# Layer norm's negated mean and variance plus epsilon on GpSimd instead of VectorE, in a two-block transformer

### Which function is being tuned?

```python
def _layernorm(x, axis=-1, eps=1e-05):
    m = jnp.mean(x, axis=axis, keepdims=True)
    v = jnp.var(x, axis=axis, keepdims=True)
    return (x - m) / jnp.sqrt(v + eps)

def reference(x, ...):                       # x: (16, 512, 128) float32
    x = x + _L0_attn_ref(_layernorm(x, axis=-1), ...)
    x = x + _L0_ffn_ref(_layernorm(x, axis=-1), ...)
    x = x + _L1_attn_ref(_layernorm(x, axis=-1), ...)
    x = x + _L1_ffn_ref(_layernorm(x, axis=-1), ...)
    return x

# _L0_attn_ref, 16 heads of 8
    scores = jax.nn.softmax(jnp.einsum('bhse,bhte->bhst', q, k) * scale, axis=-1)
    att = jnp.einsum('bhst,bhte->bhse', scores, v)
    return att @ wo.T + bo
# _L0_ffn_ref, hidden 384
    h = jax.nn.silu(gate) * up
    return jnp.einsum('bsh,dh->bsd', h, wd)
# _L1_attn_ref: the same attention with RMS norm of q and k
    q = rms_norm(q, qn_w)
    k = rms_norm(k, kn_w)
# _L1_ffn_ref: a linear layer plus gated low-rank terms of 8 experts
    gating = jax.nn.softmax(logits, axis=-1).astype(jnp.bfloat16)
    lora_out = jnp.einsum('bsr,erd,bse->bsd', mid, lora_B, gating.astype(jnp.float32))
    return result + lora_out * SCALING
```

### Which lines change?

The two instructions of `factors_in` leave VectorE's queue and stand at the head of `norm_factors` in GpSimd's, where they wait for the moments. Each is now written with two operations (times -1 plus 0; times 1 plus epsilon). The entries of `factors_in` in VectorE's table go; GpSimd's table is as it was.

```diff
--- before.py
+++ after.py
@@ -60,11 +60,11 @@
           "M2": {"tv1a": 19, "tv1b": 19, "part0_q1": 15, "part0_k1": 19},
           "E": {"xn3a": 31, "xn3b": 38, "gexp": 50}}
 DVE_AT = {"A": {"inv0": 43, "inv1": 72},
-          "S0": {"st0a": 19, "st0b": 27, "mo0": 34, "fa0": 39},
+          "S0": {"st0a": 19, "st0b": 27, "mo0": 34},
           "V0": {"tv0a": 16, "tv0b": 16},
           "M1": {"add0": 20, "st1": 20, "mo1": 20, "gm0": 31, "gm1": 33, "gm2": 38, "down": 46, "st2": 46,
                 "mo2": 47, "nw0": 58, "nw1": 61, "nw2": 65, "nw3": 66, "nw4": 66},
-          "E": {"add1": 23, "st3a": 23, "st3b": 26, "mo3": 27, "fa3": 28, "ro0": 45, "ro1": 47, "ro2": 48,
+          "E": {"add1": 23, "st3a": 23, "st3b": 26, "mo3": 27, "ro0": 45, "ro1": 47, "ro2": 48,
                 "ga0": 54, "ga1": 56, "ga2": 61, "fin": 70}}
 POOL_AT = {"A": {"no0": 55, "no1": 79},
            "S0": {"nf0": 49},
@@ -591,6 +591,9 @@
 
             def norm_factors(k, b):
 
+                pool.wait_ge(mv_done[k], b + 1)
+                pool.tensor_scalar(neg_mean[k][:, :], mv[k][:, :, 0], -1.0, 0.0, ALU.mult, ALU.add)
+                pool.tensor_scalar(vpe[k][:, :], mv[k][:, :, 1], 1.0, LN_EPS, ALU.mult, ALU.add).then_inc(var_ready[k], 1)
                 pool.wait_ge(var_ready[k], b + 1)
                 pool.tensor_tensor(rstd[k][:, :], vpe[k][:, :], half_neg[:, :], ALU.pow).then_inc(rstd_ready[k], 1)
                 pool.wait_ge(rstd_ready[k], b + 1)
@@ -957,13 +960,6 @@
                     last = dve.bn_aggr(mv[k][:, t, :], bn[k][:, t, :])
                 last.then_inc(mv_done[k], 1)
 
-            def factors_in(k, b):
-
-                dve.wait_ge(mv_done[k], b + 1)
-                dve.tensor_scalar(neg_mean[k][:, :], mv[k][:, :, 0], -1.0, None, ALU.mult)
-                dve.tensor_scalar(vpe[k][:, :], mv[k][:, :, 1], LN_EPS, None, ALU.add).then_inc(var_ready[k], 1)
-
-
             def max_tile(l, b, n):
 
                 g = unit(l, b, n)
@@ -1079,7 +1075,6 @@
             dve.wait_ge(x_loaded, 16)
             stats(0, x_in, 0)
             moments(0, 0)
-            factors_in(0, 0)
             dve.wait_ge(first_loaded["q"], 32)
             dve.tensor_scalar(bq_scaled[:, :], qk_bias[:, 0:1], QK_SCALE, None, ALU.mult).then_inc(bq_ready, 1)
             place_weights()
@@ -1088,7 +1083,6 @@
             dve.wait_ge(x_loaded, 32)
             stats(0, x_in, 1)
             moments(0, 1)
-            factors_in(0, 1)
             for t in TIMES:
                 a = max_at(t)
                 if a is not None:
@@ -1123,9 +1117,6 @@
                 b = at(DVE_DUE, "mo3", t)
                 if b is not None:
                     moments(3, b)
-                b = at(DVE_DUE, "fa3", t)
-                if b is not None:
-                    factors_in(3, b)
                 for link in range(3):
                     b = at(DVE_DUE, f"ro{link}", t)
                     if b is not None:
@@ -1147,9 +1138,6 @@
                 b = at(DVE_DUE, "mo0", t)
                 if b is not None:
                     moments(0, b)
-                b = at(DVE_DUE, "fa0", t)
-                if b is not None:
-                    factors_in(0, b)
                 b = at(DVE_DUE, "add0", t)
                 if b is not None:
                     project_add(0, x1, b)
@@ -1160,7 +1148,6 @@
                 b = at(DVE_DUE, "mo1", t)
                 if b is not None:
                     moments(1, b)
-                    factors_in(1, b)
                 for c in range(NH):
                     b = at(DVE_DUE, f"gm{c}", t)
                     if b is not None:
@@ -1175,7 +1162,6 @@
                 b = at(DVE_DUE, "mo2", t)
                 if b is not None:
                     moments(2, b)
-                    factors_in(2, b)
 
 
         @block.tensor
```

### What does the profiler show before the change?

How to read it: one execution, slowest core, us unless ns; L and a number is a source line. 1 busy time by engine, 2 the same in 40 slices (tenths; PEclk the granted TensorE clock), 3 DMA queues, 4 the chain that set the end, 5 groups by cost and what they waited for, 6 DMA issues and landing times.

```text
span 1795.3 us, 32451 instructions
## 1 busy us (share of the span) xinstructions
PE 1684.5 (94%) x10962; PEld 633.9 (35%) x10962; DVE 1543.6 (86%) x3347; ACT 1415.8 (79%) x2922; POOL 586.6 (33%) x840
## 2 busy tenths in 40 slices
PE   5999999999999999999999999999999999999995
PEld 2233333434333343333334333343433334334333
DVE  4988899898898989889898989989899898887981
ACT  2778788787978878787887988878797887777872
POOL 4224234151423324233242423415142332423311
PEclk8899999999999999999999999999999999999996
DMA  5232414223142322404232140422314142122310
GB/s 121 67 85 71 116 38 120 68 83 104 32 121 55 121 61 73 114 27 129 58 114 66 56 128 24 120 71 79 104 32 120 55 121 55 46 59 78 87 36 25
DMA packets 164024, 140.97 MB, mean 79 GB/s; under 512 B 40778, under 2 KB 145428, under 8 KB 163860
## 3 DMA queue, kind: packets, MB, share of 16 engines
q1 hardware_dynamic: 162084, 137.92, 27.6%
q10 hardware_dynamic: 1776, 0.98, 0.2%
HBM read 76.99 MB, written 55.57 MB: 74 GB/s over the span
## 4 chain that ended last, share of the span: by engine, by line
PE 62%; DVE 29%; issue 3%; ACT 2%; DMA 2%; SPq 1%; POOL 1%; DVEq 0%; ACTq 0%; POOLq 0%
DVE neg_max L973 20%; PE ps L1252 19%; PE ps L1237 14%; PE ps L1227 8%; PE ps L1273 7%; PE ps L1184 5%; PE ps L1266 3%; PE ps L1317 3%; DVE bn L949 2%; PE ps L1278 2%; DVE x L1010 2%; PE ps L1323 2%; DVE neg_high L979 1%; ACT probs L742 1%; DVE mv L957 1%
## 5 line engine op out<-in xcount | busy, mean ns | idle before, releaser
L973 DVE TENSOR_REDUCE neg_max<-ps 128x1 f32<-128x512 f32 x2048 | 1299.8, 682 | 100.2 <-PE ps L1227 91.1
L742 ACT ACTIVATE probs<-ps 128x512 f32<-128x512 f32 x2048 | 1093.3, 600 | 232.7 <-PE ps L1237 230.4
L1227 PE MATMUL ps<-k_stack,q_stack 48*128 48x512 bf16 x2048 | 679.1, 388 | 42.9 <-DVE neg_max L973 31.9
L1237 PE MATMUL ps<-q_stack,k_stack 50*128 50x512 bf16 x2048 | 632.1, 383 | 7.6 <-ACT probs L742 3.1
L1252 PE MATMUL ps<-probs,v_aug 128*32 128x512 f32 x4096 | 548.5, 608 | 0.7 <-ACT o_raw L718 0.7
L1237 PEld LDWEIGHTS ps<-q_stack,k_stack 50*128 50x128 bf16 x2048 | 148.1, 94 | 530.0 <-ACT probs L742 249.4
L1227 PEld LDWEIGHTS ps<-k_stack,q_stack 48*128 48x128 bf16 x2048 | 153.4, 93 | 227.4 <-DVE neg_max L973 202.1
L595 POOL TENSOR_TENSOR rstd<-vpe,half_neg 128x4 f32<-128x4 f32 x64 | 64.5, 1009 | 351.6 <-DVE vpe L964 351.5
L647 POOL TENSOR_TENSOR ht<-up,gs 128x512 f32<-128x512 f32 x48 | 61.1, 1273 | 223.2 <-ACT up L718 223.2
L1252 PEld LDWEIGHTS ps<-probs,v_aug 128*32 128x32 f32 x4096 | 80.7, 108 | 143.2 <-issue 73.7
L748 ACT ACTIVATE xn<-x,shift,rstd 128x128 f32<-128x128 f32 x192 | 80.7, 486 | 37.8 <-POOL shift L597 37.8
(11 more groups left out here) (117 smaller groups left out, 1579.5 us busy)
## 6 DMA issues: line engine op xcount, KB each, us to landing
rden_all<-rden_rows SPq DMA_DIRECT2D x64, 256.0 KB
q_rows<-qp SPq DMA_DIRECT2D x32, 384.0 KB, 2.9
k_rows<-kp SPq DMA_DIRECT2D x32, 384.0 KB, 2.9
q_stack<-q_rows SPq DMA_DIRECT2D x64, 192.0 KB, 3.8
k_stack<-k_rows SPq DMA_DIRECT2D x64, 192.0 KB, 4.8
q_stack<-q_rows SPq DMA_DIRECT2D x64, 144.0 KB, 2.9
k_stack<-k_rows SPq DMA_DIRECT2D x64, 144.0 KB, 3.3
q_rows<-qp SPq DMA_DIRECT2D x32, 256.0 KB, 3.1
```

Source lines behind the costliest of these rows:

```text
L742: act.activation(probs[:, g % RING, :], home("score", (l, b, u)), ACT.Exp).then_inc(exps, 1)
L973: dve.tensor_reduce(neg_max[l][:, pair // 2, col:col + 1], home("max", (l, b, n)), AX.X, ALU.max, negate=True).then_inc(max_taken, 1)
L1227: pe.matmul(home("max", (l, b, m)), q_stack[l][row:row + KROWS, pair, tok:tok + 128], k_stack[l][row:row + KROWS, pair, :], start=True, st ...
L1237: pe.matmul(home("score", (l, b, u)), k_stack[l][row:row + AROWS, pair, tok:tok + 128], q_stack[l][row:row + AROWS, pair, :], start=True, ...
```

### How long did it take before?

| what | before |
|---|---|
| median of 3 runs | 1800.41 us (1794.83 to 1801.01) |
| the profiled execution | 1797.05 us, span 1795.3 us |
| TensorE busy | 1684.5 us (94%) |
| VectorE busy | 1543.6 us (86%) |
| ScalarE busy | 1415.8 us (79%) |
| GpSimd busy | 586.6 us (33%) |

### Did it help?

The kernel needs nearly the same time, 0.27% less.

| | before | after |
|---|---|---|
| median | 1800.61 us (8 runs, 1794.56 to 1801.73) | 1794.63 us (8 runs, 1793.32 to 1796.34) |
| ratio after / before | | 0.9973, 95% interval 0.9962 to 0.9983 |
| profiled execution, span | 1797.05 us, 1795.3 us | 1793.98 us, 1792.3 us |

By the ratio the kernel is 0.27% faster; the two medians are 0.33% apart. The page after, its first and fourth parts: busy time by engine and the chain's shares.

The account below looks back on a forecast made before the run. The prediction took TensorE and VectorE to share the limit, with 62% and 29% of the chain of waits. Its sum was 1800.4 - 5.5 (VectorE's relief) + 1.5 (later shifts) = 1796.4 us, so 1796 us, range 1788 to 1804 us.

Parts of the forecast that it names:

- the pair costs VectorE 23.2 us of busy time, worth 5.5 us: VectorE's queue: two instructions of 183 and 180 ns leave 64 times, 23.2 us; 6.7 us by chain share, taken as 5.5.
- each chain ends 0.12 us later: GpSimd's factor chains: two added instructions and a handoff, less 0.36 us, end each chain 0.12 us later after the moments.
- the lateness costs 1.5 us, as ScalarE has only 2% of the chain: ScalarE's 34 waits for the shift: at most 4.1 us seen, 1.5 us charged because ScalarE has 2% of the chain.
- GpSimd's added time of 26 us is mostly free: Head of GpSimd's factor chains: it waits 351.5 us for VectorE there, so its added 26 us are mostly free.
- The rival: GpSimd's chains cost 0.5 us more, ScalarE passes on all 34 (17 us): about 1812 us; chance of over 0.5% slower 0.10.

Follow-up runs that it names:

- VectorE's repeated pair: The kernel before, with VectorE repeating the pair into spare tiles right behind the original pair, 64 times: 1809.41 us against 1797.79 us, ratio 1.0050.

### Why was the prediction right, and where its terms were off?

The forecast was 1796 us, 0.24% under 1800.4 us; measured were 1794.63 us and a ratio of 0.9973. The sign, the size and the two opposed mechanisms held: less queue time on VectorE, later shifts from GpSimd. The sizes of the two terms held less well. The gain, put at 5.5 us, was 6.7 us without norm 2's share, but part of it came by a way that was not forecast; the lateness, put at 1.5 us, was 4.7 us. These two would make 2.0 us, and the whole change brought 4.9 us (0.27%). That the number came out so near is in part luck.

**Main cause.** The gain is VectorE's queue time ahead of the next score maximum, above all at norm 1. With norm 1's pair alone on GpSimd the kernel took 1793.89 us against 1798.43 us, a ratio of 0.9975 (0.9965 to 0.9985), nearly all that the whole change brings. The maximum behind norm 1's moments starts 0.56 us after the moments' start before and 0.30 us after the change, and the later maxima stay 0.29 us early in each pair of attentions (one of block 0 and the one of block 1 after it). Its chain is also later, by 0.27 us, but ScalarE came to it 1.26 us after the shift before the change and still comes 0.79 us after it.

**A second gain, by chance of timing.** At the end of every steady block-0 attention VectorE casts the maxima while GpSimd, behind norm 3's shift, subtracts the parts of q and k. The cast took 0.31 us before, where it starts inside such a subtraction and ends 0.03 us after it, and takes 0.18 us after the change, where norm 3's shift comes 0.17 us sooner; the next maximum is 0.14 us earlier. With norm 1's pair alone moved the cast took 0.31 us, with all but norm 2 moved 0.18 us. With one spare instruction of 0.20 us ahead of each power on GpSimd, in the kernel before, it took 0.61 us and the next maximum was 0.30 us later; with the pair left out on both engines it took 0.86 us and the maximum was 0.54 us later. Over 14 steady pairs of attentions the 0.14 us make 2.0 us, an estimate.

**What held it down.** Norm 2 costs time. With its pair alone on GpSimd the ratio was 1.0026 (1.0015 to 1.0038), and with all but norm 2 moved it was 0.9963 (0.9951 to 0.9975), 1792.17 us. ScalarE starts 0.03 us after norm 2's shift and TensorE's transposes 0.14 us after ScalarE, so the chain is the path there: what VectorE gains at norm 2, 0.29 us, ends in a wait of TensorE at the transposes, and the 0.27 us of the later shift come on top. TensorE had come to them without a wait and is idle 0.60 us there after the change. TensorE's wait for normalised tiles went from 16.7 us in 5 waits to 26.3 us in 18, its wait for the maxima from 31.9 to 25.2 us.

**Step: the pair costs VectorE 23.2 us of busy time, worth 5.5 us.** The sum of mean durations was the wrong measure. Busy time fell by 11.9 us, since neighbours overlap: the second instruction starts 0.08 us behind the first. What the queue loses is set by starts and by the wait until the moments are written, 0.26 to 0.29 us a pair where it is on the path. The worth was put at 5.5 us; with all pairs but norm 2's moved the gain was 0.37% of 1797.79 us, 6.7 us (5.6 us between the medians). Of this norm 1 alone gives 0.25%, 4.5 us, and the rest is about what the shorter cast gives. That a share of the chain times the busy time came near this was errors against each other: a time twice too long, and a share that is near one at norm 1 and zero at the other three, where the maxima gain nothing that lasts.

**Step: each chain ends 0.12 us later.** It was 0.27 us (1.65 to 1.92 us from the moments' end to the shift's, norms 1 and 2). With the pair left out on both engines the power starts 0.08 us after the moments; before it starts 0.35 us after them, and after the change 0.62 us. So the pair held the power up by 0.27 us on VectorE, where the forecast took off 0.36 us, and by 0.54 us on GpSimd, where it added 0.48 us and counted one handoff for two: its starts follow at 0.26 and 0.28 us, for instructions of 196 ns. Norms 0 and 3 are not later. Norm 3's shift comes 0.17 us sooner after its moments, norm 0's 2.9 us sooner, since their pair stood one and five units behind the moments in VectorE's queue. At norm 0 this brings nothing, as ScalarE reads the shift 4.36 us after it before the change; at norm 3 it brings the shorter cast.

**Step: the lateness costs 1.5 us, as ScalarE has only 2% of the chain.** This was the largest miss: with norm 2's pair alone on GpSimd the kernel lost 0.26% of 1798.43 us, 4.7 us net of its relief (4.1 us between the medians). ScalarE's share was no measure of a chain that runs over four engines, and a mean over 64 norms hid one that has no slack, 16 times. The kernel before told it: ScalarE starts 0.03 us after norm 2's shift and TensorE's transposes 0.14 us after ScalarE, against 1.26 us at ScalarE for norm 1 and 4.36 us for norm 0. At norm 3 ScalarE starts 0.03 us after the shift as well, but TensorE reads the tiles only 5.9 us after the first is written, so both steps have to be looked at.

**Step: GpSimd's added time of 26 us is mostly free.** It held for the time: busy time rose by 26.5 us, while the wait at the head of the chains fell from 351.5 to 279.0 us. What it left out is that GpSimd's timing decides how long VectorE's cast takes. Here the change moved it to the good side; an instruction more or less in that queue moved it to the bad one.

**The rival**, that GpSimd's start and small instructions add 0.5 us a chain and all 34 waits of ScalarE pass this on, for 1812 us, had the mechanism of norm 2 right and its size too large: 0.27 us, at 16 of 64 norms.

**What stays open.** The parts do not add up to the whole. All but norm 2 (-0.37%) and norm 2 alone (+0.26%) make -0.11%, and the whole change measured -0.27%; the intervals of the three ratios, each about 0.11% to either side, allow a gap of this size. In the profiled executions, counted from the first score maximum to the last, all but norm 2 gives -5.98 us and norm 2 alone +2.98 us, together -3.0 us, and the whole change gives -3.67 us. Of these, 1.15 us stand in the first pair of attentions, where norm 2 alone and VectorE's repeated pair are also 0.7 and 0.8 us early though both are slower in the end, and 0.86 us in the last two, where the kernel before had two stretches of 3.4 us at half clock late in the run that the changed kernel's execution did not have. The pairs between give about 0.13 us each. The kernel before ran anywhere between 1794.6 and 1801.7 us beside the changed kernel, with a median of 1800.61 us, and had medians of 1797.79 and 1798.43 us beside the other kernels. So the parts account for some 2 to 3 us of the gain; how much of the rest is the clock, and how much the spread of the kernel before, the traces of single executions do not settle.

### What carries over to other kernels?

Cost a small instruction that leaves a dense queue by how much sooner the next one starts, including the wait for the result of the one ahead, and not by its duration. Before a small step is moved to an idler engine at the head of a chain, look at each instance apart for the time between the end of the chain and its consumer's start, and on to the engine that sets the pace: move those with slack (here norm 1, 0.25% faster) and keep those without (norm 2, 0.26% slower). Then look at what the idler engine does next, and which small VectorE instructions fall inside it: their duration in the trace says so.

### What did the runs show of the hardware?

- A small VectorE instruction can wait for a GpSimd instruction under way. A cast of 128x16 maxima at the same place took 0.18 us in the changed kernel, 0.31 us in the kernel before, 0.61 us with a spare instruction on GpSimd and 0.87 us with the pair on neither engine; in the last this put 0.48 us back into each pair of attentions. In each of these it started inside a GpSimd subtraction of 1.16 or 1.17 us and ended 0.03 to 0.04 us after it. In the kernel before, 68 of VectorE's instructions took over 0.06 us more than the median of their kind; every one had started inside a GpSimd instruction, and all but one ended 0.03 to 0.04 us after it. Of the Trainium skill, "SBUF — State Buffer", section "SBUF: two separate sides", says that GpSimd and VectorE compete for one pair of ports when the VectorE instruction runs in a two-port mode or has two inputs in SBUF, and that the one that starts first holds the pair for its whole instruction. The trace agrees: the subtraction of 128x16 maxima behind the cast, with two inputs in SBUF, took 0.72 us at this place in the kernel before, against a median of 0.17 us, and ended 0.03 us after GpSimd's. In which mode the cast ran the trace does not show.
- TensorE's clock can undo such savings. With the pair on neither engine the granted clock of three stretches of 10 us was 0.51 or 0.52, the lower level of 1.2 GHz, and each cost 4.0 to 4.5 us. Ahead of the first, TensorE had been busy 8.88 of 10 us, with a wait of 0.96 us for the delayed maxima at 507 us; the changed kernel was busy 9.46 of 10 us there and kept a clock of 1.00. Whether the delay made the clock fall was not tried.
- A 128x4 multiply-add takes 196 ns on GpSimd, and the next instruction that follows on it starts 0.26 to 0.28 us after its start. On VectorE the pair's two instructions, of 183 and 180 ns and independent of each other, start 0.08 us apart.
